# Sums of two attention steps in one PSUM bank, and transposed maxima in the ring of transposed scores

## The diff under test

The sums of two steps now accumulate in one bank: those of the odd step read their values 16 columns earlier, so that they fall on rows 16 to 31 of each group of 32, where the even step added zeros. ScalarE copies them out and TensorE turns them once per pair. The sums get bank 6 for themselves, the transposed maxima become a fifth entry per step in the ring of transposed scores, and the logits move to the second half of bank 7. The wait for bank 7's readers moves from the sums to the turns. Routing a tile moves from 9 to 10 steps after its first, and for the third tile ahead of the last sums. In the opening, VectorE takes the moments of the second tile after the first keys and the first normalisation, ScalarE takes the first part of the queries ahead of the third of the keys, and step 0 has four idle products instead of two at either place.

```diff
@@
 
 BANKS = 3
 SCORE_RING = 2
-SUM_RING = 4
+SUM_RING = 2
+SHIFT = VW // 2
 WEIGHT_RING = 8
 STAGE_RING = 8
 GU_RING = 3
@@
 
 
 TURNED = (2, 3, 0, 1)
-AWAKE = (20, 12, 4, 6, 2)
+AWAKE = (20, 12, 4, 6, 4)
 
 
 def f32(ap):
@@
         qm = sb("qm", [P, SCORE_RING, L], F32R)
         pr = sb("pr", [P, SCORE_RING, JOBS, KT, L])
         summed = sb("summed", [P, SUM_RING, L])
-        rec = sb("rec", [P, KT, 2, JOBS])
+        rec = sb("rec", [P, KT, JOBS, 2])
         on = sb("on", [P, 2, KT, P])
 
         x1 = sb("x1", [P, TILES, L])
@@
 
         bank = [ctx.enter_context(nc.psum_tensor(f"bank{i}", [P, TOKENS], F32)) for i in range(8)]
         s_ps = [bank[i][:].rearrange("p (a k) -> p a k", a=KT) for i in range(BANKS)]
-        st_ps = [bank[BANKS + i][:].rearrange("p (a q) -> p a q", a=KT) for i in range(BANKS)]
-        mt_ps, rt_ps = bank[6][:, 0:L], bank[6][:, L:2 * L].rearrange("p (t h e) -> p t h e", t=TILES, h=2)
-        wt_ps = bank[6][:, 0:L]
-        pv_ps, turn_ps = bank[7][:, 0:L], bank[7][:].rearrange("p (a i c) -> p a i c", a=KT, i=2)
-        o_ps = turn_ps.rearrange("p a i (j d) -> p a i j d", d=VW)
+
+
+        ring_ps = [bank[BANKS + i][:] for i in range(BANKS)]
+        pv_ps = wt_ps = bank[6][:, 0:L]
+        rt_ps = bank[7][:, L:2 * L].rearrange("p (t h e) -> p t h e", t=TILES, h=2)
+        turn_ps = bank[7][:, 0:L].rearrange("p (a c) -> p a c", a=KT)
+        o_ps = bank[7][:, 0:L].rearrange("p (a j i d) -> p a j i d", a=KT, j=JOBS, i=2)
         at_ps = bank[7][:, 0:L]
         tp_ps = [bank[7][:, 0:L]] * 2 + [bank[2][:, 0:L], bank[7][:, 0:L]]
         g_ps = [bank[2 * i][:] for i in range(GU_RING)]
@@
             t, rest = divmod(it - delay, GROUPS)
             return t if rest == 0 and 0 <= t < TILES else None
 
+        def scores_at(s, p):
+
+            return ring_ps[(5 * s + 1 + p + p // 2) % BANKS].rearrange("p (a q) -> p a q", a=KT)
+
+        def maxima_at(s):
+            return ring_ps[(5 * s - 2) % BANKS][:, 0:L]
+
 
 
         UNITS, PARTS = 2 * HALVES, HALVES + CHUNKS
@@
         DEVIATIONS = [(0, 1), (1, 2), (2, 4), (4, 5), (5, 7)]
         OFFSETS = [(2, 4), (4, 5)]
 
-        ATTENDED, TURNED_TOKENS, ROUTED = 6, 8, 9
+        ATTENDED, TURNED_TOKENS, ROUTED = 6, 8, 10
         FIRST = -AHEAD
         PAIRS = STEPS // 2
         NOW, NEXT = slice(0, 2), slice(2, 4)
@@
                 act.wait_ge(mt_done, s + 1)
                 if s >= SCORE_RING:
                     act.wait_ge(st_ready, JOBS * (s - SCORE_RING + 1))
-                act.copy(qm[:, s % SCORE_RING, :], mt_ps).then_inc(qm_done, 1)
+                act.copy(qm[:, s % SCORE_RING, :], maxima_at(s)).then_inc(qm_done, 1)
 
             def exps(s, p):
-                n = JOBS * s + p
-                act.wait_ge(st_ready, n + 1)
+                act.wait_ge(st_ready, JOBS * s + p + 1)
                 if s >= SCORE_RING:
                     act.wait_ge(pv_ready, s - SCORE_RING + 1)
-                act.activation(pr[:, s % SCORE_RING, TURNED[p]], st_ps[n % BANKS], ACT.Exp, scale=SCALE)\
+                act.activation(pr[:, s % SCORE_RING, TURNED[p]], scores_at(s, p), ACT.Exp, scale=SCALE)\
                     .then_inc(exp_done, 1)
 
-            def results(s):
-                act.wait_ge(pv_ready, s + 1)
-                if s >= SUM_RING:
-                    act.wait_ge(turn_ready, (s - SUM_RING) // 2 + 1)
-                act.copy(summed[:, s % SUM_RING, :], pv_ps).then_inc(summed_done, 1)
+            def results(u):
+                act.wait_ge(pv_ready, 2 * u + 2)
+                if u >= SUM_RING:
+                    act.wait_ge(turn_ready, u - SUM_RING + 1)
+                act.copy(summed[:, u % SUM_RING, :], pv_ps).then_inc(summed_done, 1)
 
             def high_tokens(t):
                 act.wait_ge(xt_ready, t + 1)
@@
             act.activation(warm[:], half[:], ACT.Exp)
             part_of_keys(0)
             part_of_keys(1)
+            part_of_queries(0)
             part_of_keys(2)
-            part_of_queries(0)
             part_of_keys(3)
             part_of_queries(1)
             normalise_stacked(2)
@@
             normalise_stacked(3)
             part_of_queries(3)
             for it in range(FIRST, STEPS):
-                if attends(it - 2):
-                    results(it - 2)
+                if pair_at(it) is not None:
+                    results(pair_at(it))
                 for p in range(JOBS):
                     if attends(it):
                         exps(it, p)
@@
                     first_natural_queries()
                 if it == 1:
                     gates_open()
-            results(STEPS - 2)
-            results(STEPS - 1)
+            results(PAIRS - 1)
             for n in range(4):
                 silu(n)
             high_tokens(TILES - 1)
@@
                 dve.wait_ge(rec_done, u + 1)
                 if t >= 2:
                     dve.wait_ge(at_ready, t - 1)
-                dve.tensor_tensor(on[:, t % 2].rearrange("p a (j d i) -> p a i j d", i=GROUPS, d=DH)[:, :, steps],
-                                  o_ps[:, :, :, :, 0:DH], rec[:].unsqueeze(4).broadcast_to([P, KT, 2, JOBS, DH]),
+                dve.tensor_tensor(on[:, t % 2].rearrange("p a (j d i) -> p a j i d", i=GROUPS, d=DH)[:, :, :, steps],
+                                  o_ps[:, :, :, :, 0:DH], rec[:].unsqueeze(4).broadcast_to([P, KT, JOBS, 2, DH]),
                                   ALU.mult).then_inc(on_done, 1)
 
             def residual(t):
@@
             def logits(n):
                 tiles = slice(2 * n, 2 * n + 2)
                 dve.wait_ge(lg_ready, 2 * n + 2)
-                if n == 0:
-                    dve.wait_ge(qm_done, STEPS)
                 dve.tensor_reduce(lg[:, tiles, :], rt_ps[:, tiles].rearrange("p t h e -> p t e h"), AX_X, ALU.add)\
                     .then_inc(lg_done, 1)
 
@@
             for t in range(1, 3):
                 dve.memset(f32(qs[:, t * GROUPS:(t + 1) * GROUPS, :]), 0.0).then_inc(qs_zero[t - 1], 1)
             moments(0)
-            moments(1)
             first_keys()
             normalise_stacked(0)
+            moments(1)
             moments(2)
             first_queries()
             normalise_stacked(1)
@@
                         residual(tile_at(it, ATTENDED))
                     if j == 1 and tile_at(it, ATTENDED) is not None:
                         token_moments(tile_at(it, ATTENDED))
-                    if j == 0 and tile_at(it, TURNED_TOKENS) is not None:
+                    if j == 1 and tile_at(it, TURNED_TOKENS) is not None:
                         low_tokens(tile_at(it, TURNED_TOKENS))
                 if it == 2:
                     attention_gate()
@@
                     last.then_inc(s_ready, 1)
 
             def transposed_scores(s, p, a):
-                n, j = JOBS * s + p, TURNED[p]
+                j = TURNED[p]
                 if a == 0:
+
                     if p == 0:
                         pe.wait_ge(qm_done, s + 1)
-                    if n >= BANKS:
-                        pe.wait_ge(exp_done, n - BANKS + 1)
-                last = pe.matmul(st_ps[n % BANKS][:, a, :], ks[rows_of(j), s, a * P:(a + 1) * P],
+                    elif p >= 2:
+                        pe.wait_ge(exp_done, JOBS * s + p - 1)
+                    elif s >= 1:
+                        pe.wait_ge(exp_done, JOBS * s - 1)
+                last = pe.matmul(scores_at(s, p)[:, a, :], ks[rows_of(j), s, a * P:(a + 1) * P],
                                  qm[rows_of(j), s % SCORE_RING, :], start=True, stop=True)
                 if a == KT - 1:
                     last.then_inc(st_ready, 1)
@@
                 if s == 0:
                     pe.wait_ge(ident_done, 1)
                 pe.wait_ge(max_done, JOBS * (s + 1))
-                if s >= 1:
-                    pe.wait_ge(qm_done, s)
+                if s >= 2:
+                    pe.wait_ge(exp_done, JOBS * (s - 1))
                 for a in range(KT):
-                    pe.matmul(mt_ps, mt2[:, s % SCORE_RING, a, :],
+                    pe.matmul(maxima_at(s), mt2[:, s % SCORE_RING, a, :],
                               ident3[:, 1 - a:3 - a, :].rearrange("p i c -> p (i c)"),
                               start=(a == 0), stop=False)
-                pe.matmul(mt_ps, ident3[:, 1, :], qs[:, s, :], start=False, stop=True).then_inc(mt_done, 1)
+                pe.matmul(maxima_at(s), ident3[:, 1, :], qs[:, s, :], start=False, stop=True).then_inc(mt_done, 1)
 
             def bank7_read(it):
 
@@
                     pe.wait_ge(x1_done, tile_at(it, ATTENDED) + 1)
                 if tile_at(it, TURNED_TOKENS) is not None:
                     pe.wait_ge(xl_done, tile_at(it, TURNED_TOKENS) + 1)
+                if tile_at(it, ROUTED) == 1:
+                    pe.wait_ge(lg_done, 1)
 
             def sums(s):
                 t = s // GROUPS
@@
                     pe.wait_ge(vals_in[t], 16)
                 if s == 1:
```

(31 more changed lines are left out.)

## The computation

```python
def attention(q, k, v, gamma):              # 64 batches, 64 channels, 256 positions, 8 heads of 8
    qk = einsum('bhdq,bhdl->bhql', qh, kh) / sqrt(8)
    return gamma * einsum('bhql,bhdl->bhdq', softmax(qk, axis=-1), vh).reshape(q.shape)

def ffn(x, gate_w, w_gate_proj, w_up_proj, w_down_proj):   # 4096 tokens of 256, 32 experts of 96
    masked_w = softmax_of_top8_else_zero(x @ gate_w.T)
    h = silu(einsum('th,eih->tei', x, w_gate_proj)) * einsum('th,eih->tei', x, w_up_proj)
    return einsum('tei,ehi->th', h * masked_w[:, :, None], w_down_proj)

x = x + tanh(g_xattn) * attention(layernorm(x), ctx, ctx, gamma)
x = x + tanh(g_ffn) * ffn(layernorm(x), ...)
```

## Where the time went without the edit

| what | value |
|---|---|
| time, median of 3 runs | 175.91 us (175.03 to 175.98) |
| the profiled execution's own time | 175.57 us |
| its span, slowest core (of 171.5 to 173.7) | 173.7 us |
| busy: PE, PEld, DVE, ACT, POOL | 166.1, 136.0, 137.5, 99.7, 84.3 us |
| DVE maxima L660, x64 | 40.8 us, 681 ns each |
| ACT exponentials L536, x64 | 35.1 us, 598 ns each |
| PE sums L931, x256 | 18.0 us busy |
| chain that ended last | PE 78%, DVE 10% |
| granted clock, mean of a core | 0.987 to 1.000 |

### Profiler output for the unedited kernel

The page is one execution under the profiler, slowest core; times in us unless marked ns, Lnnn a source line. Parts: engine busy times, 40 slices in busy tenths (PEclk is TensorE's granted clock), DMA queues, the critical chain, the costliest instruction groups (busy, mean ns, idle before and its releaser), DMA issues.

```text
span 173.7 us, 3672 instructions; the slowest of 8 cores (171.5 to 173.7 us)
## 1 busy us (share of the span) xinstructions
PE 166.1 (96%) x1340; PEld 136.0 (78%) x1340; DVE 137.5 (79%) x243; ACT 99.7 (57%) x197; POOL 84.3 (49%) x89
## 2 busy tenths in 40 slices
PE   7799999999999999999999999999999999999992
PEld 7778556565755776899998888888888888888991
DVE  5499969999999883786887688888888888888432
ACT  3458779989889876475458244444444444442210
POOL 6469999995859170100005445545455555553000
PEclk9999789999999999999999999999999999999999
DMA  5973596999941402000000522323310000000003
GB/s 71 284 211 121 124 334 135 331 283 328 324 154 38 148 2 91 4 0 2 4 0 0 160 55 71 98 90 102 104 52 0 0 2 4 2 0 0 0 8 113
DMA packets 10353, 16.71 MB, mean 96 GB/s; under 512 B 1504, under 2 KB 6880, under 8 KB 10336
## 3 DMA queue, kind: packets, MB, share of 16 engines
q1 hardware_dynamic: 9616, 15.97, 30.8%
q10 hardware_dynamic: 720, 0.53, 0.9%
HBM read 13.60 MB, written 0.52 MB: 81 GB/s over the span
## 4 chain that ended last, share of the span: by engine, by line
PE 78%; DVE 10%; DMA 3%; ACT 3%; issue 2%; POOL 2%; ACTq 1%; DVEq 0%; POOLq 0%
PE bank L977 38%; PE bank L1017 20%; PE bank L931 6%; DVE mt L660 6%; PE bank L885 4%; DMA sl<-in_qk_stack 3%; PE bank L873 2%; PE bank L939 2%; PE bank L906 2%; ACT pr L536 1%; PE bank L857 1%; DVE x L681 1%; DVE st L686 1%; PE bank L960 1%; PE bank L909 1%
## 5 line engine op out<-in xcount | busy, mean ns | idle before, releaser
L444 POOL TENSOR_TENSOR w_lo<-ws,w_hi 128x768 fp32r<-128x768 f32 x24 | 49.2, 2051 | 50.8 <-ACT w_hi L557 50.1
L660 DVE TENSOR_REDUCE mt<-bank 128x2 fp32r<-128x512 f32 x64 | 40.8, 681 | 2.5 <-PE bank L873 1.9
L977 PE MATMUL bank<-xh,w_hi 128*128 128x512 f32 (+1 forms) x120 | 42.6, 355 | 0.0
L977 PE MATMUL bank<-xl,w_hi 128*128 128x512 f32 (+1 forms) x120 | 41.8, 348 | 0.0
L977 PE MATMUL bank<-xh,w_lo 128*128 128x512 f32 (+1 forms) x120 | 41.7, 348 | 0.0
L778 DVE TENSOR_TENSOR hf<-su,wb 128x512 f32<-128x512 f32 (+1 forms) x30 | 40.5, 1351 | 0.1
L536 ACT ACTIVATE pr<-bank 128x512 f32<-128x512 f32 x64 | 35.1, 598 | 3.7 <-PE bank L885 2.8
L567 ACT ACTIVATE sl<-bank 128x512 f32<-128x512 f32 (+1 forms) x30 | 15.1, 510 | 37.3 <-PE bank L977 37.3
L770 DVE TENSOR_TENSOR su<-sl,bank 128x512 f32<-128x512 f32 (+1 forms) x30 | 17.2, 578 | 14.5 <-issue 9.1
L1017 PE MATMUL bank<-w_hi,ks 128*128 128x256 f32 x96 | 27.0, 281 | 0.0
L1017 PE MATMUL bank<-w_lo,ks 128*128 128x256 f32 x96 | 26.9, 280 | 0.0
(11 more groups left out here) (97 smaller groups left out, 216.1 us busy)
## 6 DMA issues: line engine op xcount, KB each, us to landing
ws<-in_w_all SPq DMA_DIRECT2D x24, 384.0 KB, 4.8
vals<-in_v_cols SPq DMA_DIRECT2D x3, 512.0 KB, 7.5
ks<-k_hi SPq DMA_DIRECT2D x6, 128.0 KB, 4.2
qs<-q_hi SPq DMA_DIRECT2D x6, 128.0 KB, 3.5
su<-in_qk_stack SPq DMA_DIRECT2D x4, 128.0 KB, 5.4
xin<-in_x_rows SPq DMA_DIRECT2D x4, 128.0 KB, 4.5
knat<-in_k_stack SPq DMA_DIRECT2D x3, 128.0 KB, 4.8
vals<-in_v_cols SPq DMA_DIRECT2D x1, 384.0 KB, 5.8
```

Source lines behind the costliest of these rows:

```text
L444: pool.tensor_tensor(w_lo[:, c % WEIGHT_RING, :], ws[:, c % STAGE_RING, :], f32(w_hi[:, c % WEIGHT_RING, :]), ALU.subtract).then_inc(w_lo_ ...
L660: dve.tensor_reduce(mt2[:, s % SCORE_RING, :, row], s_ps[(JOBS * s + j) % BANKS], AX_X, ALU.max, negate=True).then_inc(max_done, 1)
L977: last = pe.matmul(ps, w[:, r, col], x[:, k, tokens], start=(k == 0 and w is w_hi and x is xh), stop=(k == KT - 1 and w is w_lo))
```

## Forecast, written ahead of the run

The prediction took VectorE to set the pace in the attention steps. Its terms, -0.4 (idle time), -0.7 (end of stage), -0.4 (clock) and +0.3 (opening), summed to -1.2 us: 174.7 us, range 172.7 to 176.9.

## On the chip

The kernel now needs 0.87% more time.

| what | before | after |
|---|---|---|
| time, median of 7 runs each | 175.98 us (175.03 to 176.64) | 177.1 us (176.44 to 178.05) |
| ratio, 95% interval | | 1.0087 (1.0058 to 1.0117): slower, by less than 2% |
| the profiled execution's own time | 175.57 us | 177.1 us |
| spans of its eight cores | 171.5 to 173.7 us | 173.4 to 175.3 us |
| granted clock, mean of a core | 0.987 to 1.000 | 0.997 to 1.000 |

The ratios leave out slow executions, those over 1.5% above the fastest of the same kernel or with one die of four cores over 1% longer than the other at a lower clock.

What follows compares the result with a forecast made beforehand.

Steps and rivals of the forecast that it cites:

- VectorE sets the pace of the attention: Attention steps: VectorE sets the pace, busy 9.52 us of the 10 between 40 and 50 us; its operations all remain.
- Of VectorE's idle time 0.4 us comes back, and the ring costs nothing in the sum: Attention steps: the sums' waits for the shared bank go, returning about 0.4 us of VectorE's idle time.
- The rival: Attention steps: fourth transposed score waits for its step's second exponential, starving VectorE 0.2 us in 14 steps; near 177.5 us; slower: 0.21.
- The end of the stage gains 0.7 us: End of the attention stage: earlier turn of the attended tile, fewer transposes and earlier routing save 0.7 us in sum.
- The turn of the attended tile: End of the stage: without its wait behind a copy of sums it moves ahead of the last maxima, an estimated 0.5 us.
- The two transposes fewer: End of the stage: four transposes of 0.66 us become two, about 0.3 us less.
- The idle products give 0.4 us by the clock: Between 20 and 30 us, granted clock 0.84: extra idle products may keep the clock up on some cores, 0.4 us gained.
- The opening loses 0.3 us: Opening: second tile's moments and aggregate move behind the first normalisation, idle time before the queries' product swallows half; 0.3 us later.

## Afterwards

### Why the change made the kernel slower, and where the prediction went wrong

**Main cause.** The transposed maxima take a fifth slot per step in a ring of three PSUM banks, so that the third and fourth transposed scores of a step wait for the first and second exponentials of the same step. On the slowest core TensorE's weight loads for the transposed scores waited for these exponentials 14 times between 20 and 60 us, 4.0 us in all; before the change they never did. The scores for VectorE's next maxima come behind that wait in TensorE's order, and VectorE, which sets the pace, lost it: on cores at full clock (granted 1.00) the stretch from its first to its last maximum grew from 49.0 to 50.7 us. With the ring alone put into the kernel before, the stretch was 51.1 us. With the first two exponentials of each step cut to half of their columns in the changed kernel, the weight loads' waits fell to 0.5 us in all and the stretch to 48.7 to 48.9 us on three of four cores at full clock (49.6 on the fourth). With the other two cut instead, which no score of the step waits for, the waits stayed at 4.0 us and the stretch at 50.7 us.

**The sum at full clock.** Stage of maxima +1.7 us, the piece from the last maximum to the last turn of tokens +0.3 us, first maximum about +0.1 us on the mean of eight cores (9.11 to 9.25 us): +2.1 us. It agrees with the spans of all cores at a mean clock above 0.995, 171.96 us before and 174.12 us after on the mean of 51 cores each. The time rose by less, 1.1 us by the medians and 1.5 us by the ratio of 1.0087. It is that of the slowest core; before the change this was a core with a lowered clock in 9 of 10 runs (such cores had spans 1.1 us longer on the mean), after it in 4 of 7. So a part of the loss at full clock was probably made up by the clock; no run shows how much.

**VectorE sets the pace of the attention: right.** It was busy for 9.5 us of 10 before. On one core at full clock in both, its waits for scores grew by 1.6 us (0.7 to 2.3) and its stretch of maxima by 1.7 us.

**Of VectorE's idle time 0.4 us comes back, and the ring costs nothing in the sum: this step failed.** The forecast was 174.7 us, 1.2 us less than before; it measured 177.1. The ring's wait was left out of the sum and taken only for a rival, at 0.2 us in each of 14 steps. At full clock the stretch of maxima grew by 1.7 us where 0.4 us was to come back. The rival also named only the fourth transposed score; by the code the third waits for an exponential of its own step as well. The trace of before had the number: the first half of a step's transposed scores starts at 28.20 us, the two exponentials run from 28.73 to 29.81 us, and the scores that came behind the second half started at 29.46. Had the second half waited for both exponentials, these scores would have started near 29.85 us, 0.4 us later, with VectorE idle for only 0.48 us of 10. After the change they started 0.42 us later in the step (1.68 against 1.26 us from its first half), and VectorE stood idle for 0.35 us there. The rival had the mechanism, at a chance of 0.21. That its time, 177.5 us, came so near to 177.1 is in part luck: it makes the stage 2.4 us longer (2.8 less the 0.4 to come back), where it grew by 1.7, and it keeps the 0.7 us of gain at the end, where 0.3 us was lost. Whether the rest of the change gives VectorE any idle time back is not shown: with the first two exponentials cut the stretch was 0.1 to 0.3 us below 49.0 on three cores, but these exponentials are also less work.

A wait between the reader of a slot and its next writer has to stay. The Trainium skill's page "PSUM — Partial Sum Buffer", section "PSUM bank collisions raise a hardware error", asks that accesses of two engines to one bank, such as TensorE's writes and ScalarE's reads, be kept apart by semaphores. No run here shows such a collision.

**The end of the stage gains 0.7 us: failed by 1.0 us.** The last-maximum-to-last-turn piece grew by 0.3 us. The turn of the attended tile did lose its wait for a copy of sums, but came later and not earlier, 0.59 us after the last maximum (61.74 - 61.15) instead of 0.12 (59.94 - 59.82): the routing of the second tile, moved by one step, took its place. That routing, 0.56 us, and 0.27 us of the turn now stand ahead of the transposition of the last maxima, which starts 0.87 us after the last maximum (62.02 - 61.15) where it was 0.56 (60.38 - 59.82). The moved routing was not tried alone, but the traces show that it takes the 0.3 us only together with the ring's wait: with the ring alone and the routing in its old place the transposition starts 0.55 us after the last maximum and the piece is 13.9 us, and with the first two exponentials cut and the routing moved it is 0.55 and 13.9 us again. So even without the ring's delay nothing is won there.

The two transposes fewer were sized about right, 0.41 us for 0.66. But from the transposition of the last maxima to the last turn of the attended tile it takes 10.15 us as before: the routing of the third tile, 0.37 us, now stands ahead of that turn. The last turn of tokens then waited 0.6 to 0.7 us for its input instead of 0.2, since that routing is no longer between the two turns.

**The idle products give 0.4 us by the clock: the mechanism right, the size not resolved.** On each core that had lost the full clock the stretch was about 1.1 us longer; after, all eight kept it between 10 and 30 us. With the idle products alone in the kernel before, all eight kept it too, at 49.0 to 49.3 us. In the time of that kernel nothing was resolved (ratio 0.9996, interval 0.9950 to 1.0043), as single cores still fell in some runs.

Two lines of the chain of before show the two levels: at a grant of 0.50, or 1.2 GHz, the products of one step's sums took 1.87 us, at 1.00, or 2.4 GHz, 1.00 us.

```profile
20.34 1.87 PE bank L931 x16
...
24.27 1.00 PE bank L931 x16
```

The Trainium skill's page "TensorE: Matmul & The Clock Gate", section "Part 1: The HAM clock gate", names the same two levels; the trace agrees.

**The opening loses 0.3 us: of that size, not settled.** The first maximum came 0.14 us later on the mean of eight cores, and over three profiles with either order (24 cores each) 9.09 against 9.37 us, while the cores of one execution differ by up to 2 us, in part with the arrival of their data: before, VectorE waited 2.2 us for one load on one core and 0.3 us on another.

### What to carry to other kernels

Before a buffer is added to a ring, write down for each slot which earlier reader it now waits for, and lay that wait over one step of the trace: here, with the second half behind both exponentials, the scores came 0.4 us too late for the engine that sets the pace, and taking load off ScalarE helped only where the ring waited for it. An operation freed of a wait can gain nothing, as here, if another one is moved ahead of it in the same engine's order. Where the slowest of several cores is timed, compare the cores at full clock first: here they lost 2.1 us, and the medians of the time differed by 1.1.

### What the runs showed of the hardware

In one execution of the kernel before, five of eight cores lost the full clock between 10 and 30 us (the slowest for about 3 us, at 0.50) and three did not. Four products on zeros instead of two at each of two places changed it: with them 61 of 64 cores (8 runs) kept a mean clock above 0.995, against 51 of 80 (10 runs) with two. They do not hold it always: with two of a step's four exponentials cut to half and TensorE's work unchanged, four of eight cores fell in one execution and two of eight in another. Why is not shown.
